# Rotating K and Q: halves swapped by TensorE through a permutation matrix, both products taken from PSUM by VectorE, the sum by GpSimd

## The chip, the cores and the metric

The kernel runs as one program on the 8 cores of one Trainium2 chip. Each core handles 256 of the 2048 tokens (every eighth one) and computes the keys and values of all 2048 itself. The metric is the device time of one execution in microseconds (us), taken at the slowest core; lower is better. The median of 3 runs of the kernel before is 342.4 us (340.92 to 343.74).

## The reference, cut to what matters

One transformer layer: attention with ternary-quantised weights, a residual and a layer norm, then a gated feed-forward with int8 weights, a residual and a layer norm. The change is in the first third, where q and k are projected and rotated:

```python
q = split_heads(_bitlinear(x, w_q))      # 16 heads of 32
k = split_heads(_bitlinear(x, w_k))
cos, sin = _rope_tables(t, HEAD_DIM)
q = _apply_rope(q, cos, sin)             # concat([x1*cos - x2*sin, x1*sin + x2*cos])
k = _apply_rope(k, cos, sin)
scores = einsum(q, k) * scale            # then causal mask, softmax, probs @ v
```

x1 and x2 are the two halves (16 and 16) of a head. The kernel writes the same as `x * cos + swap(x) * sin`, where `swap` exchanges the halves and the sign of the sine lies in the table.

## The kernel before, in words

**Stages.** `project_program` quantises the weights, projects V, K and Q, rotates K and Q, splits them into a high and a low part, sends K to DRAM and finds the largest score of every query. `attention_program` and `feed_forward_program` follow; the change does not touch them.

**Products.** `PRODUCTS` lists 36 projections in a fixed order: blocks of four, v0, v1, k0, q0, k1, v2, k2, k3, v3 (a letter and a block of 512 tokens; "k3,2" is the product of k3 for rows 256 to 383). Each makes 128x512 values (q: 128x256) in one PSUM bank by 12 matmuls: four slices of the inner dimension, called parts here, with three matmuls each (high by high, high by low, low by high). `NUMBER` is the place in that order; a product's bank is `NUMBER % 4`, so its bank must have been copied out four products earlier (`prod_copied`, in `multiply`).

**The rotation, before.** For rotated product u, numbered by `TURN`: ScalarE (ACT) copies the bank to `proj[u % 2]` (L522). VectorE (DVE) swaps the halves of it by a stream shuffle (L642, `turn`) and multiplies that by the sine (L650); GpSimd (POOL) multiplies `proj` by the cosine (L318, `by_cosine`), and for the six products of `SINE_BY_POOL` also does the sine (L324); DVE adds the two (L661, `add_parts`). ACT takes the high part (L534 for k, L528 for q; `high`), POOL the low part (L338, `low`), and SyncE (SP) stores both to DRAM (L229, L231). There are two buffers of each of `proj`, `turned` and `rotated`.

**Order.** Each engine has its own program, written out by hand, and they meet by semaphores. POOL's loop per product is: cosine of u, perhaps sine of u, then `low` of u-1. ACT's is: copy u, then `high` of u-1. DVE's, while product r is multiplied, is: shuffle and sine of product r-1, half of the maxima, the sum of r-1, the other maxima.

**Maxima.** 64 units, four heads each: scores of 128 keys against the core's queries, by matmuls (L433) and a mask matmul (L438) into two pairs of PSUM banks 4 to 7, folded by DVE into `run_max` (L669, L673). `BESIDE` says beside which product they are made; they stand between its parts. Before: v2,0 none, v2,1 five, v2,2 five, v2,3 six, the eight products of k2 and k3 four each, v3,1 sixteen. The first one waits for `q_diag`, the queries laid out per head, which ACT fills by `clear_diagonal` (L541) and `place_queries` (L551, two after product k1,2 and two after k1,3).

**The end of the stage.** After the last maximum (`max_ready` = 64) SP loads the queries again in 12 DMAs (L284), behind the loads of the first keys (L98), which wait until the last rotated K has been stored. Attention begins with the matmul of L841, which needs these DMAs.

**Weights.** Twelve slices of weights are quantised ahead of the products; each needs a full fp32 matmul `mean_magnitudes` (L380), two PSUM operations by DVE (L619, L621), a product by POOL (L296) and a copy by ACT (L495). ACT's program takes `copy_values` of v1,0 and v1,1 behind slice 8, and of v1,2 and v1,3 behind slice 9.

Of the kernel before, what the change touches and what calls it, by code (L numbers as in the profile page):

```python
# [5 lines left out]
ALU = mybir.AluOpType  # L6
# [9 lines left out]
P = 128  # L16
# [45 lines left out]
SINE_BY_POOL = [u for u, (kind, b, g) in enumerate(ROTATED) if kind == "k" and (b == 2 and g % 2 or b == NB - 1)]  # L62
# [6 lines left out]
BESIDE.update({("v", 2, 1): 5, ("v", 2, 2): 5, ("v", 2, 3): 6})  # L69
# [32 lines left out]
def project_program(nc, x_t, xq_t, w_t, rope, rope_q, hidden, parts, v_all, q_hi, q_lo, tail_rows, mask, ident16,  # L102
# [8 lines left out]
    with ExitStack() as ctx:  # L111
# [15 lines left out]
        hidden_t = sb("hidden_t", [P, STRIP], F32)  # L127
# [24 lines left out]
        turn_done, cos_done, rope_done = sem("turn_done"), sem("cos_done"), sem("rope_done")  # L152
        sin_by_dve, sin_by_pool = sem("sin_by_dve"), sem("sin_by_pool")
# [43 lines left out]
        with nc.Block() as block:  # L197
            @block.sync
            def _(sp):
# [16 lines left out]
                def load_rope(b):  # L216
                    if b < 2:

                        wait_low_tokens(sp, 1)
                    else:  # L220

                        sp.wait_ge(rope_done, TURN["k", b - 2, G - 1] + 1)
# [68 lines left out]
            def _(pool):  # L291
# [16 lines left out]
                def by_cosine(u):  # L308
                    w, table = tokens(u)
                    kind, b, _ = ROTATED[u]  # L310
                    pool.wait_ge(prod_copied, NUMBER[ROTATED[u]] + 1)
                    if kind == "q":
                        pool.wait_ge(rope_own_loaded, 16)
                    else:
                        pool.wait_ge(rope_loaded[b % 2], 16 * (b // 2 + 1))
# [5 lines left out]
                def by_sine(u):  # L321
                    w, table = tokens(u)
                    pool.wait_ge(turn_done, u + 1)
                    nc.gpsimd.tensor_tensor(turned[:, u % 2, 0:w], turned[:, u % 2, 0:w], table[:, 1, :],  # L324
                                            ALU.mult).then_inc(sin_by_pool, 1)
# [35 lines left out]
                for product in PRODUCTS:  # L361
                    u = TURN.get(product)
                    if u is not None:
                        by_cosine(u)
                        if u in SINE_BY_POOL:
                            by_sine(u)
# [961 lines left out]
```

## Time and profile before

| what | us |
|---|---|
| median of 3 runs | 342.4 |
| the profiled execution, device time | 344.49 |
| its slowest core, core 1: first to last instruction | 342.7 |
| its eight cores | 337.3 to 342.7 |
| VectorE busy / TensorE busy / ScalarE / GpSimd, core 1 | 240.8 / 285.7 / 147.5 / 129.2 |
| first rotated product copied (core 1) to first matmul of attention | 50.7 to 184.8 |

All rows are of one execution, and of core 1 where no other core is named. A row of the timeline gives the start, the duration, engine, line and operation; "x2" means two in a row merged; a square bracket gives the idle time ahead of it and what ended it. PE is TensorE. The ends of matmuls are modelled, so the distance from one start to the next is the price of one.

### The profile page before, as it was taken

The page shows a single profiled execution, that of the slowest core. Times are in us where ns is not written, and L with a number is a line of the kernel's source. Part 1 is how long each engine was busy: PE and PEld are TensorE (multiplying, and loading weights), DVE is VectorE, ACT ScalarE, POOL GpSimd, SP SyncE. Part 2 cuts the span into 40 slices and gives each one's busy share as a digit, 9 for nine tenths or more (in the row PEclk, how much of TensorE's full clock was granted, in tenths as well). Part 3 has the DMA queues.
Part 4 walks back from the last instruction along what each step waited for, and adds up shares of the span by engine and source line. Part 5 has one row for each costly group of instructions (what it writes and reads, how often), then busy time and mean ns, then how long its engine had stood idle before and what let it go on. Part 6 is the DMA issues. An engine that isn't in the chain of part 4 may idle for free. (4 is left out here: it accounts for less than half of the span.)

```text
span 342.7 us, 5359 instructions; the slowest of 8 cores (337.3 to 342.7 us)
## 1 busy us (share of the span) xinstructions
PE 285.7 (83%) x1988; PEld 216.7 (63%) x1988; DVE 240.8 (70%) x327; ACT 147.5 (43%) x247; POOL 129.2 (38%) x115
## 2 busy tenths in 40 slices
PE   0799999696389988897994997999989758999980
PEld 0377778575256666565773566666767347899970
DVE  0695789999999999995352599689899633551115
ACT  1875662266611131453243354456566043533320
POOL 2387476667610377884000043040311011442223
PEclk9999999989699999998597598799999896999996
DMA  6936431334340012295999399798600000000001
GB/s 87 304 131 142 165 123 64 123 122 147 127 154 2 0 64 92 92 233 228 202 203 214 91 262 263 208 254 202 139 3 3 0 0 0 2 0 2 0 3 61
DMA packets 19002, 38.65 MB, mean 113 GB/s; under 512 B 2336, under 2 KB 4384, under 8 KB 18848
## 3 DMA queue, kind: packets, MB, share of 16 engines
q1 hardware_dynamic: 18976, 38.31, 41.3%
q8 instruction: 16, 0.26, 0.3%
q14 instruction: 10, 0.08, 0.1%
HBM read 27.81 MB, written 8.91 MB: 107 GB/s over the span
## 5 line engine op out<-in xcount | busy, mean ns | idle before, releaser
L938 ACT ACTIVATE at_probs<-ps 128x1024 f32<-128x1024 f32 (+7 forms) x64 | 38.6, 624 | 30.5 <-PE ps L846 29.7
L962 DVE TENSOR_TENSOR at_acc<-at_probs,at_acc 128x960 f32<-128x960 f32 (+14 forms) x60 | 48.5, 809 | 4.2 <-ACT at_probs L938 0.4
L433 PE MATMUL ps<-q_diag,pj_k_hi 128*128 128x256 f32 (+8 forms) x100 | 31.5, 383 | 15.7 <-ACT q_diag L551 8.4
L673 DVE TENSOR_TENSOR pj_run_max<-ps,pj_run_max 128x960 f32<-128x960 f32 (+14 forms) x60 | 39.6, 683 | 6.9 <-PE ps L438 6.3
L433 PEld LDWEIGHTS ps<-q_diag,pj_k_hi 128*128 128x128 f32 x100 | 19.7, 207 | 23.1 <-ACT q_diag L551 8.8
L807 POOL TENSOR_TENSOR at_w_abs<-at_w_abs,at_w_scale 128x512 f32<-128x512 f32 x4 | 5.7, 1418 | 74.7 <-DVE at_w_abs L970 74.7
L318 POOL TENSOR_TENSOR pj_rotated<-pj_proj,pj_rope_t 128x512 f32<-128x512 f32 x16 | 22.9, 1432 | 26.7 <-ACT pj_proj L522 25.7
L395 PE MATMUL ps<-wv_hi,xt_hi 128*128 128x512 f32 x64 | 30.7, 480 | 2.0 <-DVE wv_lo L627 2.0
L395 PE MATMUL ps<-xt_hi,wk_hi 128*128 128x512 f32 x64 | 29.1, 454 | 3.9 <-ACT pj_proj L522 3.9
L1233 DVE SCALAR_TENSOR_TENSOR v_all<-ps,s_gu,v_all 128x256 f32<-128x256 f32 x16 | 7.7, 483 | 31.7 <-PE ps L1136 30.1
L661 DVE TENSOR_TENSOR pj_rotated<-pj_rotated,pj_turned 128x512 f32<-128x512 f32 (+1 forms) x20 | 27.8, 1390 | 2.7 <-POOL pj_turned L324 2.3
L1112 POOL TENSOR_TENSOR ff_fuse_lo<-v_all,ff_fuse_hi 128x256 fp32r<-128x256 f32 x16 | 15.0, 936 | 37.2 <-ACT ff_fuse_hi L1188 37.2
L395 PE MATMUL ps<-wv_hi,xt_lo 128*128 128x512 f32 x64 | 26.0, 406 | 0.0
L395 PE MATMUL ps<-wv_lo,xt_hi 128*128 128x512 f32 x64 | 26.0, 406 | 0.0
L395 PE MATMUL ps<-xt_lo,wk_hi 128*128 128x512 f32 x64 | 25.7, 402 | 0.0
L338 POOL TENSOR_TENSOR pj_k_lo<-pj_rotated,pj_k_hi 128x512 fp32r<-128x512 f32 x16 | 20.9, 1309 | 12.3 <-ACT pj_k_hi L534 12.3
L395 PE MATMUL ps<-xt_hi,wk_lo 128*128 128x512 f32 x64 | 25.6, 399 | 0.0
L296 POOL TENSOR_TENSOR v_all<-v_all,pj_run_max 128x512 f32<-128x512 f32 x12 | 17.2, 1433 | 19.2 <-DVE v_all L621 19.2
L862 PE MATMUL ps<-at_probs,v_all 128*32 128x256 f32 (+15 forms) x512 | 24.1, 309 | 0.0
L841 PE MATMUL ps<-q_diag,xt_hi 100*128 100x256 f32 x80 | 17.2, 348 | 7.8 <-DMA q_diag<-q_lo 5.0
L522 ACT ACTIVATE pj_proj<-ps 128x512 f32<-128x512 f32 (+1 forms) x20 | 10.9, 546 | 26.3 <-PE ps L395 26.3
L514 ACT ACTIVATE v_all<-ps 128x512 f32<-128x512 f32 x16 | 9.1, 592 | 28.3 <-PE ps L395 28.2
(163 smaller groups left out, 704.4 us busy)
## 6 DMA issues: line engine op xcount, KB each, us to landing
parts<-pj_k_hi SPq DMA_DIRECT2D x16, 256.0 KB, 2.0
parts<-pj_k_lo SPq DMA_DIRECT2D x16, 256.0 KB, 2.1
xt_hi<-parts SPq DMA_DIRECT2D x15, 256.0 KB, 5.8
xt_lo<-parts SPq DMA_DIRECT2D x15, 256.0 KB, 6.5
v_all<-w_t SPq DMA_DIRECT2D x12, 256.0 KB, 7.9
x_raw<-x_t SPq DMA_DIRECT2D x6, 512.0 KB, 4.9
w_i<-w_ffn SPq DMA_DIRECT2D x4, 768.0 KB, 7.7
wk_hi<-parts SPq DMA_DIRECT2D x9, 256.0 KB, 4.7
```

The costliest lines, as they stand in the source:

```text
L296: nc.gpsimd.tensor_tensor(w_abs[:, n % 4, :], w_abs[:, n % 4, :], w_sign[:, n % 4, :], ALU.mult).then_inc(quant_done, 1)
L318: nc.gpsimd.tensor_tensor(rotated[:, u % 2, 0:w], proj[:, u % 2, 0:w], table[:, 0, :], ALU.mult).then_inc(cos_done, 1)
L338: nc.gpsimd.tensor_tensor(to, rotated[:, u % 2, 0:w], hi.bitcast(F32), ALU.subtract).then_inc(split_lo, 1)
L395: last = nc.tensor.matmul(to, lhs, rhs, start=(k == 0 and n == 0), stop=(k == KC - 1 and n == 2))
L433: nc.tensor.matmul(to, keys, q_diag[:, g, n * heads:(n + 1) * heads, TQ - made:], start=True, stop=False)
L661: nc.vector.tensor_tensor(rotated[:, u % 2, 0:w], rotated[:, u % 2, 0:w], turned[:, u % 2, 0:w], ALU.add).then_inc(rope_done, 1)
L673: nc.vector.tensor_tensor(there, here, there, ALU.max).then_inc(max_taken, 1)
L841: nc.tensor.matmul(banks[:, h // 2, h % 2, :], k_slots[s % NS][0:NROW, h, (j % TB) * P:(j % TB + 1) * P], q_stack[0:NROW, g, h, :], start= ...
L862: last = nc.tensor.matmul(ps_y[rows, g % 2, 0, seen(e)], v_all[:, j, g * P + h * HD:g * P + (h + 1) * HD], probs[:, e % PR, h, seen(e)], s ...
L938: nc.scalar.activation(to, here[:, :, :, seen(e)], ACT.Exp, scale=SCALE).then_inc(exp_done, 1)
L962: nc.vector.tensor_tensor(a, p, a, ALU.add).then_inc(added, 1)
L1112: nc.gpsimd.tensor_tensor(fuse_lo[:, o % 2, :], fuse[:, o % 2, :], fuse_hi[:, o % 2, :].bitcast(F32), ALU.subtract).then_inc(fuse_lo_done, 1)
```

## The change

TensorE swaps the halves: `swap_rows`, a 128x128 permutation made once by a stream shuffle of the identity, is multiplied with `proj` in fp32 into PSUM bank 3 (`swap_halves`), after the second part of the next product. DVE multiplies the product's own bank by the cosine and bank 3 by the sine; POOL adds. Bank 3 is thereby taken from the products, which use three banks (`bank_of`). The maxima stand four to each product of v2, and `place_queries` moves one product earlier.

```diff
+RING = 3
+TURN_BANK = RING
-BESIDE.update({("v", 2, 1): 5, ("v", 2, 2): 5, ("v", 2, 3): 6})
+BESIDE.update({("v", 2, i): 4 for i in range(4)})
+        def bank_of(r):
+            return r if r < TB else (r - TB) % RING
 # POOL
-                def by_cosine(u):
...
-                    at_least(pool, split_lo, u - 1)
-                    nc.gpsimd.tensor_tensor(rotated[:, u % 2, 0:w], proj[:, u % 2, 0:w], table[:, 0, :],
-                                            ALU.mult).then_inc(cos_done, 1)
+                def add_parts(u):
+                    w, _ = tokens(u)
+                    pool.wait_ge(cos_done, u + 1)
+                    pool.wait_ge(sin_done, u + 1)
+                    nc.gpsimd.tensor_tensor(rotated[:, u % 2, 0:w], rotated[:, u % 2, 0:w], turned[:, u % 2, 0:w],
+                                            ALU.add).then_inc(rope_done, 1)
 # PE
-                    at_least(pe, prod_copied, NUMBER[product] - 3)
+                    r = NUMBER[product]
+                    reused = max(n for n in range(r) if bank_of(n) == bank_of(r)) + 1
+                    at_least(pe, prod_copied, reused)
+                    at_least(pe, cos_done, sum(other in TURN for other in PRODUCTS[:reused]))
...
+                        if before is not None and k == 1:
+                            swap_halves(before)
+                def swap_halves(u):
...
+                    pe.wait_ge(prod_copied, NUMBER[ROTATED[u]] + 1)
+                    at_least(pe, sin_done, u)
+                    nc.tensor.matmul(ps[:, TURN_BANK, 0:w], swap_rows[:], proj[:, u % 2, 0:w], start=True,
+                                     stop=True).then_inc(swapped, 1)
 # ACT
-                    at_least(act, rope_done, u - 1)
+                    at_least(act, swapped, u - 1)
-                    if product in (("k", 1, 2), ("k", 1, 3)):
-                        place_queries(range(2 * i - 4, 2 * i - 2))
+                    if product in (("k", 1, 1), ("k", 1, 2)):
+                        place_queries(range(2 * i - 2, 2 * i))
 # DVE
-                    nc.vector.stream_shuffle(turned[:, u % 2, 0:w], proj[:, u % 2, 0:w], swap).then_inc(turn_done, 1)
...
+                    dve.wait_ge(prod_copied, r + 1)
...
+                    at_least(dve, split_hi, u - 1)
+                    at_least(dve, split_lo, u - 1)
+                    nc.vector.tensor_tensor(rotated[:, u % 2, 0:w], ps[:, bank_of(r), 0:w], table[:, 0, :],
+                                            ALU.mult).then_inc(cos_done, 1)
+                def by_sine(u):
+                    w, table = tokens(u)
+                    dve.wait_ge(swapped, u + 1)
+                    at_least(dve, rope_done, u - 1)
+                    nc.vector.tensor_tensor(turned[:, u % 2, 0:w], ps[:, TURN_BANK, 0:w], table[:, 1, :],
+                                            ALU.mult).then_inc(sin_done, 1)
```

On POOL, at products k0,0 to k0,3, the kernel before has (names: `pj_` is the prefix of this stage, what stands in brackets are the semaphores waited on):

```order
L318 TENSOR_TENSOR pj_rotated<-pj_proj,pj_rope_t 128x512 [waits pj_rope_loaded0,pj_prod_copied] x2
L338 TENSOR_TENSOR pj_k_lo<-pj_rotated,pj_k_hi 128x512 [waits pj_split_hi]
L318 TENSOR_TENSOR pj_rotated<-pj_proj,pj_rope_t 128x512 [waits pj_split_lo,pj_rope_loaded0,pj_prod_copied]
L338 TENSOR_TENSOR pj_k_lo<-pj_rotated,pj_k_hi 128x512 [waits pj_split_hi]
L318 TENSOR_TENSOR pj_rotated<-pj_proj,pj_rope_t 128x512 [waits pj_split_lo,pj_rope_loaded0,pj_prod_copied]
```

and the changed kernel, in the same place:

```order
L318 TENSOR_TENSOR pj_rotated<-pj_rotated,pj_turned 128x512 [waits pj_sin_done,pj_cos_done] x2
L332 TENSOR_TENSOR pj_k_lo<-pj_rotated,pj_k_hi 128x512 [waits pj_split_hi]
L318 TENSOR_TENSOR pj_rotated<-pj_rotated,pj_turned 128x512 [waits pj_sin_done,pj_cos_done]
L332 TENSOR_TENSOR pj_k_lo<-pj_rotated,pj_k_hi 128x512 [waits pj_split_hi]
L318 TENSOR_TENSOR pj_rotated<-pj_rotated,pj_turned 128x512 [waits pj_sin_done,pj_cos_done]
```

The cosine in front of each low part has become the sum, which waits for two operations of DVE where the cosine waited for ACT's copy.

On DVE, at the last two products of k1 and the first maxima, before:

```order
L642 STREAM_SHUFFLE pj_turned<-pj_proj 128x512 [waits pj_rope_done,pj_prod_copied]
L650 TENSOR_TENSOR pj_turned<-pj_turned,pj_rope_t 128x512 [waits pj_turn_done,pj_rope_loaded1]
L661 TENSOR_TENSOR pj_rotated<-pj_rotated,pj_turned 128x512 [waits pj_cos_done,pj_sin_by_dve]
L669 COPY pj_run_max<-ps 128x1024 [waits pj_max_ready] x2
L673 TENSOR_TENSOR pj_run_max<-ps,pj_run_max 128x4x240 [waits pj_max_taken,pj_max_ready] x2
```

and now:

```order
L655 TENSOR_TENSOR pj_rotated<-ps,pj_rope_t 128x512 [waits pj_split_hi,pj_split_lo,pj_rope_loaded1,pj_prod_copied]
L663 TENSOR_TENSOR pj_turned<-ps,pj_rope_t 128x512 [waits pj_rope_done,pj_swapped]
L655 TENSOR_TENSOR pj_rotated<-ps,pj_rope_t 128x512 [waits pj_split_hi,pj_split_lo,pj_rope_loaded1,pj_prod_copied]
L671 COPY pj_run_max<-ps 128x1024 [waits pj_max_ready] x2
L663 TENSOR_TENSOR pj_turned<-ps,pj_rope_t 128x512 [waits pj_rope_done,pj_swapped]
L675 TENSOR_TENSOR pj_run_max<-ps,pj_run_max 128x4x240 [waits pj_max_taken,pj_max_ready] x2
```

Three operations per product have become two, both reading `ps` (PSUM), and the last sine of k1 stands behind the first two maxima. The cosine waits for the low part of the product before the last (`pj_split_lo`).

On PE, in the middle of product k2,1 (the swap is that of k2,0), now:

```order
L387 MATMUL ps<-xt_hi,wk_hi 128x512
L387 MATMUL ps<-xt_lo,wk_hi 128x512
L387 MATMUL ps<-xt_hi,wk_lo 128x512
L423 MATMUL ps<-pj_proj,pj_swap_rows 128x512 [waits pj_sin_done,pj_prod_copied]
L441 MATMUL ps<-q_diag,pj_k_hi 128x320 [waits pj_max_taken]
L441 MATMUL ps<-q_diag,pj_k_hi 128x320
```

Before, the three matmuls of the part were followed by the unit of maxima at once:

```order
L395 MATMUL ps<-xt_hi,wk_hi 128x512
L395 MATMUL ps<-xt_lo,wk_hi 128x512
L395 MATMUL ps<-xt_hi,wk_lo 128x512
L433 MATMUL ps<-q_diag,pj_k_hi 128x320 [waits pj_max_taken]
L433 MATMUL ps<-q_diag,pj_k_hi 128x320
```

The swap has been put between the second part and the second unit; there are 20 such matmuls, one per rotated product.

## Rows read from the trace of the kernel before

**Rows 1.** The spans and granted clocks of the cores: core 1.

```profile
core 1: 342.7 us, clock 0.917
```

**Rows 2.** Busy time by windows: window, length, PE, PEld, DVE, ACT, POOL, clock, DMA.

```profile
80.00:100.00 20.00, 10.63 (x45) 6.98 (x44) 19.45 (x22) 9.59 (x14) 10.34 (x8) 0.83 0.47 170
...
160.00:170.00 10.00, 9.94 (x36) 7.46 (x36) 3.59 (x12) 2.85 (x3) 0.00 (x0) 0.51 0.76 169
```

**Rows 3.** The waits from 0 to 165 us: who waited for whom, total, times, longest.

```profile
PE ps L433 <- ACT q_diag L551: 8.4, 1, 8.4
...
PE ps L433 <- DVE pj_run_max L673: 6.3, 8, 1.9
```

**Rows 4.** Groups of instructions by line, 0 to 165 us: count, busy us, mean ns.

```profile
L661 DVE TENSOR_TENSOR pj_rotated<-pj_rotated,pj_turned 128x512 f32<-128x512 f32 (+1 forms) x20 | 27.8, 1390 | 2.7 <-POOL pj_turned L324 2.3
...
L338 POOL TENSOR_TENSOR pj_k_lo<-pj_rotated,pj_k_hi 128x512 fp32r<-128x512 f32 x16 | 20.9, 1309 | 12.3 <-ACT pj_k_hi L534 12.3
...
L650 DVE TENSOR_TENSOR pj_turned<-pj_turned,pj_rope_t 128x512 f32<-128x512 f32 x10 | 16.4, 1636 | 1.0
...
L324 POOL TENSOR_TENSOR pj_turned<-pj_turned,pj_rope_t 128x512 f32<-128x512 f32 x6 | 7.8, 1295 | 1.9 <-DVE pj_turned L642 1.9
```

**Rows 5.** Timeline of PE around one full fp32 matmul (two records, L380).

```profile
41.14 1.02 PE L380 MATMUL ps<-v_all,mean_of 128*128 128x512 f32 x2
41.59 0.79 PE L395 MATMUL ps<-wv_hi,xt_hi 128*128 128x512 f32 x1
42.22 0.40 PE L395 MATMUL ps<-wv_hi,xt_lo 128*128 128x512 f32 x1
42.45 0.39 PE L395 MATMUL ps<-wv_lo,xt_hi 128*128 128x512 f32 x1
```

**Rows 6.** Timeline of ACT where the first rotated product is copied.

```profile
43.58 1.06 ACT L514 ACTIVATE v_all<-ps 128x512 f32<-128x512 f32 x2
...
50.73 1.11 ACT L522 ACTIVATE pj_proj<-ps 128x512 f32<-128x512 f32 x2
```

**Rows 7.** Timeline of DVE: the last weight slice, and the first maxima.

```profile
47.44 0.68 DVE L619 SCALAR_TENSOR_TENSOR pj_run_max<-ps,pj_run_max 128x512 f32<-128x512 f32 x1
48.04 0.68 DVE L621 SCALAR_TENSOR_TENSOR v_all<-ps,v_all 128x512 f32<-128x512 f32 x1
...
95.26 2.35 DVE L669 COPY pj_run_max<-ps 128x1024 f32<-128x1024 f32 x2
```

**Rows 8.** Timeline of PE: starts of neighbouring parts with one unit of maxima between.

```profile
101.78 0.47 PE L395 MATMUL ps<-wv_hi,xt_hi 128*128 128x512 f32 x1
...
103.01 0.48 PE L395 MATMUL ps<-wv_hi,xt_hi 128*128 128x512 f32 x1
...
136.97 0.47 PE L395 MATMUL ps<-xt_hi,wk_hi 128*128 128x512 f32 x1
...
137.99 0.47 PE L395 MATMUL ps<-xt_hi,wk_hi 128*128 128x512 f32 x1
```

**Rows 9.** Timeline of PE, product v3,1: a wait, its second part, v3,2's first part.

```profile
154.94 0.39 PE L395 MATMUL ps<-wv_hi,xt_hi 128*128 128x512 f32 x1
...
158.13 0.39 PE L433 MATMUL ps<-q_diag,pj_k_hi 128*128 128x256 f32 x1 [1.95 <-DVE pj_run_max L673]
...
158.73 0.47 PE L395 MATMUL ps<-wv_hi,xt_hi 128*128 128x512 f32 x1
...
167.83 0.78 PE L395 MATMUL ps<-wv_hi,xt_hi 128*128 128x512 f32 x1
```

**Rows 10.** The same two parts on core 3.

```profile
158.44 0.47 PE L395 MATMUL ps<-wv_hi,xt_hi 128*128 128x512 f32 x1
...
164.62 0.47 PE L395 MATMUL ps<-wv_hi,xt_hi 128*128 128x512 f32 x1
```

**Rows 11.** Timeline of SP: last store of K, first key loads, loads of the queries.

```profile
159.81 0.32 SPq L231 DMA_DIRECT2D parts<-pj_k_lo  x1
161.92 1.55 SPq L98 DMA_DIRECT2D xt_lo<-parts  x3
...
168.04 5.20 SPq L284 DMA_DIRECT2D q_diag<-q_hi  x8
```

**Rows 12.** The first matmul of attention, core 1.

```profile
184.80 1.22 PE L841 MATMUL ps<-q_diag,xt_hi 100*128 100x256 f32 x4 [5.04 <-DMA q_diag<-q_lo]
```

**Rows 13.** Core 3: SP's first key loads, and the first matmul of attention.

```profile
161.62 1.54 SPq L98 DMA_DIRECT2D xt_lo<-parts  x3
...
180.94 1.23 PE L841 MATMUL ps<-q_diag,xt_hi 100*128 100x256 f32 x4 [5.34 <-DMA q_diag<-q_lo]
```

More of the change, by code:

```diff
@@ L60 @@
 TURN = {product: u for u, product in enumerate(ROTATED)}
-SINE_BY_POOL = [u for u, (kind, b, g) in enumerate(ROTATED) if kind == "k" and (b == 2 and g % 2 or b == NB - 1)]
+RING = 3
+TURN_BANK = RING
 MAXIMA = [(b * TB + j, 2 * a + n) for b in range(NB) for a in range(G // 2) for j in range(TB) for n in range(2)]
@@ L386, in part @@
                     out = slice(i * P, (i + 1) * P)
-                    to = ps[:, NUMBER[product] % 4, :]
+                    to = ps[:, bank_of(NUMBER[product]), :]
                     for n, (wp, xp) in enumerate(((0, 0), (0, 1), (1, 0))):
@@ L399, in multiply @@
                     kind, b, _ = product
-                    at_least(pe, prod_copied, NUMBER[product] - 3)
+                    r = NUMBER[product]
+                    reused = max(n for n in range(r) if bank_of(n) == bank_of(r)) + 1
+                    at_least(pe, prod_copied, reused)
+                    at_least(pe, cos_done, sum(other in TURN for other in PRODUCTS[:reused]))
+                    before = TURN.get(PRODUCTS[NUMBER[product] - 1])
                     pe.wait_ge(w_lo_done, KC * (1 + "vkq".index(kind)))
@@ L416, in multiply @@
                             step(g)
+                def swap_halves(u):
+                    w, _ = tokens(u)
+                    if u == 0:
+                        pe.wait_ge(swap_set, 1)
+                    pe.wait_ge(prod_copied, NUMBER[ROTATED[u]] + 1)
+                    at_least(pe, sin_done, u)
+                    nc.tensor.matmul(ps[:, TURN_BANK, 0:w], swap_rows[:], proj[:, u % 2, 0:w], start=True,
+                                     stop=True).then_inc(swapped, 1)
                 def max_unit(m):
@@ L513, in copy_values @@
                         act.wait_ge(w_lo_done, NW)
-                    nc.scalar.activation(v_all[:, b * TB + t, :], ps[:, r % 4, :], ACT.Copy).then_inc(prod_copied, 1)
+                    nc.scalar.activation(v_all[:, b * TB + t, :], ps[:, bank_of(r), :], ACT.Copy).then_inc(prod_copied, 1)
                 def copy(u):
@@ L519, in copy @@
                     act.wait_ge(prod_ready, r + 1)
-                    at_least(act, rope_done, u - 1)
-                    nc.scalar.activation(proj[:, u % 2, 0:w], ps[:, r % 4, 0:w], ACT.Copy).then_inc(prod_copied, 1)
+                    at_least(act, swapped, u - 1)
+                    nc.scalar.activation(proj[:, u % 2, 0:w], ps[:, bank_of(r), 0:w], ACT.Copy).then_inc(prod_copied, 1)
                 def high(u):
@@ L648, in turn @@
                         dve.wait_ge(rope_loaded[b % 2], 16 * (b // 2 + 1))
-                    dve.wait_ge(turn_done, u + 1)
-                    nc.vector.tensor_tensor(turned[:, u % 2, 0:w], turned[:, u % 2, 0:w], table[:, 1, :],
-                                            ALU.mult).then_inc(sin_by_dve, 1)
-                def add_parts(u):
-                    w, _ = tokens(u)
-                    by_pool = sum(v <= u for v in SINE_BY_POOL)
-                    if u in SINE_BY_POOL:
-                        dve.wait_ge(sin_by_pool, by_pool)
-                    else:
-                        dve.wait_ge(sin_by_dve, u + 1 - by_pool)
-                    dve.wait_ge(cos_done, u + 1)
-                    nc.vector.tensor_tensor(rotated[:, u % 2, 0:w], rotated[:, u % 2, 0:w], turned[:, u % 2, 0:w],
-                                            ALU.add).then_inc(rope_done, 1)
+                    at_least(dve, split_hi, u - 1)
[8 more added lines that the diff above has]
+                                            ALU.mult).then_inc(sin_done, 1)
                 def take_max(m):
@@ L682, in negate_maxima @@
                                             negate=True).then_inc(neg_done, 1)
+                dve.wait_ge(consts, 2)
+                nc.vector.stream_shuffle(swap_rows[:], ident[:], swap).then_inc(swap_set, 1)
                 for n in range(NW + 1):
@@ L701, in _ @@
                     if before is not None:
-                        turn(before)
+                        by_cosine(before)
                         kind, _, g = PRODUCTS[r - 1]
@@ L708, in _ @@
                     if before is not None:
-                        add_parts(before)
+                        by_sine(before)
                     for m in units[half:]:
```

32 lines of the change are left out of this document (8 added, 24 removed).

## The prediction

> **What bounds the kernel now.** I read the spans of the cores first [rows 1], then the busy time by windows: from 80 to 100 us DVE is busy 19.45 of 20 us and PE only 10.63, and from 160 to 170 PE is busy but at a granted clock of 0.51, which is the lower of its two levels (1.2 GHz) for nearly the whole stretch [rows 2]. Then the waits: PE stood still 8.4 us for `place_queries`, and 6.3 us in eight pieces for maxima that DVE took late [rows 3]. So the stage of projections is DVE's from the first rotated product to about 155 us. Last the groups: DVE's sum takes 1390 ns in the mean and its sine 1636 [rows 4]; DVE's weight step with one operand in PSUM takes 0.68 and the next starts 0.60 later [rows 7]. The stage ends for attention by a chain of transfers: last K stored at 159.8, key loads from 161.9, query loads from 168.0, first matmul at 184.8 after 5.04 us of waiting for them [rows 11, 12]. What the change is worth is therefore read at two times, the last store of K and the last maximum.
>
> **What it removes and adds.** Away from DVE: 20 sums (27.8 us), the sines (16.4 us for the ten wide ones it did), 20 shuffles. Onto DVE: 16 pairs of PSUM multiplies of 512 columns at 0.60 start to start, 19.2 us, and 4 pairs of half the width, some 3 us. Away from POOL: 20 cosines and 6 sines; onto it 20 sums. The busy sum of DVE falls by well over 20 us, but a sum of busy time is not time; what counts is who is late next.
>
> The new multiply (PSUM by SBUF into SBUF) is not in the trace. Its nearest row is L621, same operands and width, 0.68; the far rows are 0.60 (a start-to-start distance) and 1.64 (the old sine, both inputs in SBUF). I take 0.62 to the next start and 0.68 to its end. POOL's sum is not in the trace either: nearest are L324 with 1295 ns and L338 with 1309 in the mean [rows 4]; I take 1.27 to the next start; the upper end is 1.5, the lower 1.2.
>
> What the old rows show is that DVE with two SBUF inputs is slow here (1390 and 1636 ns) and with one PSUM input it is not (680, while POOL works). The Trainium skill says this as a rule: on the page "SBUF — State Buffer", section "Who interferes with whom", a DVE instruction with two SBUF inputs contends with a GpSimd instruction that reads SBUF, and one with at most one SBUF input does not. By that rule both multiplies are free of POOL and the sum below holds; by the old mean of 1390 they would add 0.7 each and every turn of the ring below would be 1.4 longer.
>
> The swap is a full fp32 matmul of 128x512. Its price is that of L380: from 41.14 to 42.22 less one spacing of 0.23 (42.22 to 42.45) is 0.85 us [rows 5]. 16 of them and 4 of half width: 15.3 us onto PE, nine of them behind the first maximum.
>
> **The ring of POOL and DVE, first product to first maximum.** The cosine of u+1 writes the buffer that `low(u-1)` reads, and `low(u-1)` stands on POOL behind the sum of u, which waits for the sine of u. So one turn is cosine 0.62, sine 0.68, hop 0.08, sum 1.27, low 1.27, hop 0.05: 4.0 us. For q, at half width, and with one low part of tokens (0.62) between cosine and sine, I estimate 3.0 to 3.5. PE needs 12 x 0.23 + 0.85 = 3.6 a product, so PE is not the bound here, the ring is.
>
> Start: with three banks, v1,3 must wait for the copy of v1,0, which ACT makes from 43.58 on [rows 6]; PE would have begun at 41.99, so it begins 2.2 late. The last `mean_magnitudes` comes 2.2 late, at 46.9 to 47.9, where DVE took it at 47.44 [rows 7]: 0.5 reaches the chain. ACT's first copy moves from 50.73 to about 51.3, the cosine of k0,0 to 52.05. k0,1 follows by PE's own pace at 55.0 (its swap ends 56.5), k0,2 at 59.9 (behind sum and low), then turns of 4.0, 4.0 for k0,3 and q0,0, 3.5 and twice 3.0 to q0,3, 3.0 to k1,0, 3.4 to k1,1, 4.0 and 4.0: the cosine of k1,3 at 91.8, ended at 92.4. The first maximum stood at 95.26 [rows 7]; it now stands at 92.4 if its matmul is there. That one waits for `place_queries`, which now ends at some 88.6 (ACT copies k1,2 at 85.9, then 2.1 us), so it is. Gain here 2.9 us. But PE had by then done v2,0 and part of v2,1; now it has done two parts of v2,0. The wait of 8.4 was partly cover, and 2.7 us of products lie open.
>
> **From the first maximum to v3,1, by PE.** PE is the bound here, because DVE has some 17 us of maxima and 0.6 of sine beside v2, and less later. The first maximum is taken at 93.55. A part and a unit together take 1.23 us at 416 columns (101.78 to 103.01) and 1.02 at 448 in one bank (136.97 to 137.99) [rows 8]; wider ones in proportion up to 1.34. v2: 16 slots are 20.4, of which 17.0 are left behind the first maximum. k2: 16 slots of 1.19 to 1.11, 18.4, and three swaps, 2.55. k3: 16.2 and four swaps, 3.4. v3,0: 12 x 0.23 and one swap, 3.55. Sum 61.1; for waits of PE in between I leave 1.0 of the 6.3 [rows 3]. v3,1 begins at 155.65; before it was 154.94 [rows 9]. So the 2.9 us gained are given back to the nine swaps (7.65 us) and the open products. In k3 the ring with two maxima inside (0.08 + 1.27 + 1.27 + 0.05 + 0.62 + 0.55 + 0.55 + 0.62 = 5.0) is as long as PE's product (4.05 + 0.85 = 4.9): no reserve.
>
> **v3,1 and the end.** Before, PE waited 1.95 us in v3,1 for DVE, and at the lower clock it went from part two at 158.73 to v3,2 at 167.83, 9.1 us; core 3, with the same wait, kept its clock and took 158.44 to 164.62, 6.2 us [rows 9, 10]. Now the sine of k3,3 is done when v3,1 begins, so the wait goes and with it, I expect, the fall of the clock. v3,1 takes 8.3 (four groups of 2.06): last maximum at about 164, 4 us earlier than on core 1. The last K: sine of k3,3 ends at 155.0, sum 156.35, low of k3,2 157.6, low of k3,3 158.9, stored from 159.2, 0.6 earlier than 159.81 [rows 11]. Key loads begin 0.6 earlier; the query loads no longer wait for the last maximum but for the issue of these loads, 161.3 and three sets of loads of some 1.6 each (the first took 1.55), 166.1, 1.9 earlier than 168.04. The first matmul of attention moves by something between 0.6 and 1.9, since the DMA queues carry both; I take 1.4. From there nothing changes. 344.49 - 1.4 = 343.1 for an execution like the profiled one; that stood 2.1 above the median of 342.4, so the median comes to 341.0. A gain of over 1%, which a measurement of this kernel can about tell from none, would be below 339.0.
>
> **Rivals.** (a) The transfers gain more. Core 3, where the last maximum was not late, began attention 19.3 us behind its key loads [rows 13], core 1 22.9 us [rows 11, 12]. If that is what the late query loads cost, the key loads at 161.3 give 180.6, 4.2 earlier: 338.2. Against it: cores share the memory, and all eight would ask at once. (b) The clock falls all the same in v3,1: three groups in 9.1 us in place of 6.2 and one before them, some 4 us, last maximum at 168 as before; the query loads are as late as before and about nothing is gained: 342.2. The trace has this on one of the two cores shown. The Trainium skill, "TensorE: Matmul & The Clock Gate", section "A second HAM failure mode: psum-queue depth-cycling", says that short idles between groups of matmuls can make the clock swing; here the 6.3 us of waits for maxima before 155 us lay at a full clock, so I give it no stage of its own, and by the rule the time would be that of (b). (c) Slower: the ring is longer than I add up. It decides from k0,2 to k1,3 (ten turns) and again in k3 (four). If the sum takes 1.5 and each hop 0.15 more, a turn is 0.55 longer: ten turns 5.5, and in k3, where there is no reserve, four turns 2.2; 341.0 + 7.7 = 348.7. For it: POOL's means of 1295 and 1309 ns lie above my 1.27, and q's turns hold two-SBUF operations of DVE. It decides as soon as a turn exceeds 4.3 us, where the gain of the first stretch is spent. (d) The change doesn't relieve DVE: the multiplies take the old 1390 ns; a turn is 5.4, fourteen turns 20 us: 360. Against it stand all rows with a PSUM input.
>
> **How the numbers follow.** Forecast 0.40, (a) 0.24, (b) 0.16, (c) 0.18, (d) 0.02. Faster than 339.0: (a) and a little of the forecast's own spread, 0.28. Slower than 345.8: (c) mostly and (d), 0.19. Within 1%: 0.53. The forecast's own range is 339.5 to 343. The range reaches to 337.0 for (a) and to 346.5 for the short end of (c).
>
> **What would show it.** In the profile after: swap matmuls 0.85 us apart from their successors; multiplies of DVE at 0.68; cosines 4.0 us apart in k0 and k1; first maximum at 92 to 93; PE almost without waits from there to v3,1, which begins near 155.6; clock 1.00 from 160 to 165 on most cores; last store near 159; attention near 183.4 on the slowest core. The prediction is wrong if turns exceed 4.3 us, if v3,1 begins after 158, or if attention begins before 181 or after 186.

## The result, and the profile after

The changed kernel is slower. Its median is 350.06 us (347.99 to 357.48, five runs) against 342.60 (340.92 to 343.96, five runs) of the kernel before on the same chip. The ratio is 1.0185 with an interval of 1.0154 to 1.0215, some 6.3 us; that is clearly slower, but not clearly by 2%. One of the five runs, 357.48 us, fell in a slower state, in which the cores of one die are granted a lower clock, and all ratios here leave such runs out. The predicted time was 341.0, the range 337.0 to 346.5. The profiled execution took 350.28 us; before it took 344.49.

The cores come first. The page and the view of the cores say of the changed kernel:

```profile
span 348.2 us, 5433 instructions; the slowest of 8 cores (340.6 to 348.2 us)
...
PE 295.3 (85%) x2028; PEld 221.1 (63%) x2028; DVE 205.0 (59%) x295; ACT 148.4 (43%) x247; POOL 115.9 (33%) x109
...
core 1: 341.8 us, clock 0.943
core 2: 348.2 us, clock 0.928
```

Core 1, of which every row ahead of the prediction but core 3's was taken, is faster than before [rows 1], by 0.9 us. Core 2 is now the slowest, and it is 6.4 us behind core 1. DVE is busy for 35.8 us less than it was (205.0 on core 2, before 240.8 on core 1). So two questions stand: what went wrong on core 2, and why did 35.8 us of relief buy so little elsewhere.

The groups of core 2 from 0 to 165 us (count, busy us, mean ns, idle time ahead and what ended it) show that the single operations of the rotation cost what was forecast:

```profile
L675 DVE TENSOR_TENSOR pj_run_max<-ps,pj_run_max 128x960 f32<-128x960 f32 (+14 forms) x52 | 37.6, 743 | 6.3 <-PE ps L446 5.4
L655 DVE TENSOR_TENSOR pj_rotated<-ps,pj_rope_t 128x512 f32<-128x512 f32 x16 | 11.0, 690 | 26.3 <-POOL pj_k_lo L332 21.0 <-POOL q_lo L332 4.0 <-ACT pj_proj L530 1.3
L663 DVE TENSOR_TENSOR pj_turned<-ps,pj_rope_t 128x512 f32<-128x512 f32 x16 | 10.9, 684 | 1.5 <-PE ps L423 1.4
```

Cosine and sine take 0.69 us, where the sum and the sine before took 1.39 and 1.64 [rows 4]. The row of the cosine also says what it waits for: 21.0 us for POOL's low part of K. From k0,2 to k1,3 the two multiplies and POOL take turns, so POOL stands still while they run, and these rows alone don't show what they would cost beside it. Two rows of DVE and the two of POOL that ran beside them, same core, do:

```profile
37.62 1.37 DVE L635 TENSOR_TENSOR wk_lo<-v_all,wk_hi 128x512 fp32r<-128x512 f32 x1 [0.60 <-ACT wk_hi L503]
...
126.02 0.68 DVE L655 TENSOR_TENSOR pj_rotated<-ps,pj_rope_t 128x512 f32<-128x512 f32 x1
```

```profile
37.17 1.28 POOL L302 TENSOR_TENSOR v_all<-v_all,pj_run_max 128x512 f32<-128x512 f32 x1 [5.08 <-DVE v_all L629]
...
125.93 2.54 POOL L311 TENSOR_TENSOR xt_lo<-x_raw,xt_hi 128x512 fp32r<-128x512 f32 x2
```

The cosine, with one operand in PSUM, takes 0.68 us although POOL works; L635, with both in SBUF, takes 1.37 beside POOL, and 0.69 at 53.71, where POOL stands still. The rule of the Trainium skill weighed in the prediction ("SBUF — State Buffer", "Who interferes with whom") says the same: two SBUF inputs of DVE contend with a POOL instruction that reads SBUF, one does not. These rows agree with it.

DVE's timeline of core 2, the cosines of k0,0, k0,2, k0,3 and q0,0 and the first maximum:

```profile
54.31 0.68 DVE L655 TENSOR_TENSOR pj_rotated<-ps,pj_rope_t 128x512 f32<-128x512 f32 x1
...
62.55 0.69 DVE L655 TENSOR_TENSOR pj_rotated<-ps,pj_rope_t 128x512 f32<-128x512 f32 x1 [2.80 <-POOL pj_k_lo L332]
...
66.64 0.69 DVE L655 TENSOR_TENSOR pj_rotated<-ps,pj_rope_t 128x512 f32<-128x512 f32 x1 [2.80 <-POOL pj_k_lo L332]
...
70.72 0.42 DVE L655 TENSOR_TENSOR pj_rotated<-ps,pj_rope_own 128x256 f32<-128x256 f32 x1 [2.79 <-POOL pj_k_lo L332]
...
96.46 2.35 DVE L671 COPY pj_run_max<-ps 128x1024 f32<-128x1024 f32 x2
```

A turn of the ring is 66.64 - 62.55 = 4.09 us; 4.0 was forecast. But the first cosine stands at 54.31, not at 52.05. The windows of core 2 (columns as in [rows 2]) show a lower clock ahead of it:

```profile
46.00:48.00 2.00, 2.00 (x6) 1.56 (x5) 1.78 (x3) 0.00 (x0) 1.30 (x2) 0.50 0.07 12
...
80.00:100.00 20.00, 19.66 (x85) 13.87 (x84) 9.53 (x14) 12.46 (x18) 9.58 (x10) 1.00 0.32 118
100.00:120.00 20.00, 20.00 (x113) 14.35 (x112) 17.51 (x18) 2.82 (x5) 3.35 (x3) 1.00 0.20 66
...
160.00:170.00 10.00, 9.17 (x56) 7.04 (x55) 5.27 (x17) 5.50 (x5) 3.76 (x3) 1.00 0.41 151
```

Three things are to be seen. From 46 to 48 us PE runs at 0.50, the lower of its two levels (1.2 GHz). From 80 to 100 DVE is busy 9.53 us where it was 19.45 [rows 2], and PE has gone from 10.63 to 19.66. From 160 to 170 the clock is 1.00 where it was 0.51 [rows 2]: the fall in v3,1 is gone. PE's timeline of core 2 at product v1,3, and at the first part of v3,1 and of v3,2:

```profile
44.48 0.50 PE L387 MATMUL ps<-wv_hi,xt_hi 128*128 128x512 f32 x1 [2.04 <-ACT v_all L522]
...
48.90 1.05 PE L372 MATMUL ps<-v_all,mean_of 128*128 128x512 f32 x2
...
160.31 0.39 PE L387 MATMUL ps<-wv_hi,xt_hi 128*128 128x512 f32 x1
...
168.64 0.47 PE L387 MATMUL ps<-wv_hi,xt_hi 128*128 128x512 f32 x1
```

and of core 1 at v1,3:

```profile
42.68 0.50 PE L387 MATMUL ps<-wv_hi,xt_hi 128*128 128x512 f32 x1 [1.75 <-ACT v_all L522]
...
45.58 1.02 PE L372 MATMUL ps<-v_all,mean_of 128*128 128x512 f32 x2
```

and of core 6 at v1,3, with its window from 46 to 48 us:

```profile
44.34 0.50 PE L387 MATMUL ps<-wv_hi,xt_hi 128*128 128x512 f32 x1 [2.01 <-ACT v_all L522]
```

```profile
46.00:48.00 2.00, 2.00 (x9) 1.34 (x8) 1.64 (x3) 0.59 (x1) 1.31 (x2) 1.00 0.25 25
```

All three wait for the copy of v1,0, as forecast. Core 1 keeps its clock and needs 2.9 us for the product. On core 2 the clock falls behind the wait, and the product takes 4.4. Core 6 waits as long and begins the product within 0.2 us of core 2, but keeps its clock. Its first cosine stands at 52.62, core 2's at 54.31: the fall costs core 2 some 1.5 to 1.7 us. The rest of core 2's distance to core 1 was there before the fall, since core 1 could begin v1,3 at 42.68.

The stage's end. SP's timeline of core 2 (last store of K, first key load that waits for it, loads of the queries), and the first matmul of attention:

```profile
164.35 0.32 SPq L237 DMA_DIRECT2D parts<-pj_k_lo  x1
167.41 1.60 SPq L99 DMA_DIRECT2D xt_lo<-parts  x3
...
172.54 6.29 SPq L290 DMA_DIRECT2D q_diag<-q_hi  x8
...
192.12 1.22 PE L845 MATMUL ps<-q_diag,xt_hi 100*128 100x256 f32 x4 [12.51 <-DMA q_diag<-q_lo]
```

Against [rows 11, 12] the last store is 4.5 us later, and attention 7.3 later. PE waits 12.51 us for the queries where it waited 5.04. Core 1 has these points at 160.98 and 185.34. Its windows over the transfers, before (first row) and after, read the same in their last two columns:

```profile
164.00:184.00 20.00, 15.36 (x79) 12.05 (x78) 7.95 (x12) 6.64 (x7) 0.00 (x0) 0.84 1.07 211
```

```profile
164.00:184.00 20.00, 11.69 (x73) 9.22 (x71) 7.12 (x9) 6.65 (x7) 0.00 (x0) 0.89 1.05 209
```

The DMA queues were as busy before as after: a share of 1.07 and 1.05, at the same 210 GB/s. On core 1 the way from the last store to attention is as long as before (24.4 us, before 25.0); what has grown is the part of it for which PE has nothing left to do.

Reading the same four points off the timelines of all cores gives the table that the experiments are judged by. Each value is the mean over the 8 cores of one profiled execution; in brackets the latest core. "Start" is the first rotating operation on DVE; the other columns are the stretches from there to the first maximum, on to the last store of K, and on to the first matmul of attention.

| kernel | start | to first maximum | to last store | to attention | attention begins |
|---|---|---|---|---|---|
| before | 50.9 (51.9) | 43.8 | 64.6 | 23.8 | 183.1 (184.8) |
| after | 51.7 (54.3) | 42.0 | 67.9 | 25.3 | 186.9 (192.1) |

So 0.8 us was lost at the start, 1.8 gained up to the first maximum, 3.3 lost behind it and 1.5 in the transfers: 3.8 in the mean. On the slowest core of each it was +2.8, -1.6, +3.3 and +2.8: 7.3. Of that, 1.8 came back behind attention's start (348.2 - 192.1 is 156.1, before 342.7 - 184.8 is 157.9), in a part that the change doesn't touch.

### The profile page after: what moved, and what is told of

It is laid out like the page before. It is cut to its first block and busy times, and to the rows that moved or that the text cites. A ratio compares the mean times of both kernels' runs of the same rounds, so it can differ in the third digit from the quotient of the medians.

```text
span 348.2 us, 5433 instructions; the slowest of 8 cores (340.6 to 348.2 us)
## 1 busy us (share of the span) xinstructions
PE 295.3 (85%) x2028; PEld 221.1 (63%) x2028; DVE 205.0 (59%) x295; ACT 148.4 (43%) x247; POOL 115.9 (33%) x109
## 5 line engine op out<-in xcount | busy, mean ns | idle before, releaser
L942 ACT ACTIVATE at_probs<-ps 128x1024 f32<-128x1024 f32 (+7 forms) x64 | 38.6, 624 | 35.4 <-PE ps L850 34.7
L318 POOL TENSOR_TENSOR pj_rotated<-pj_rotated,pj_turned 128x512 f32<-128x512 f32 (+1 forms) x20 | 23.5, 1177 | 60.2 <-DVE pj_turned L663 60.2
L387 PE MATMUL ps<-xt_hi,wk_hi 128*128 128x512 f32 x64 | 31.1, 486 | 0.0
L1116 POOL TENSOR_TENSOR ff_fuse_lo<-v_all,ff_fuse_hi 128x256 fp32r<-128x256 f32 x16 | 15.0, 937 | 37.2 <-ACT ff_fuse_hi L1192 37.2
L655 DVE TENSOR_TENSOR pj_rotated<-ps,pj_rope_t 128x512 f32<-128x512 f32 x16 | 11.0, 690 | 26.3 <-POOL pj_k_lo L332 21.0
L387 PE MATMUL ps<-xt_lo,wk_hi 128*128 128x512 f32 x64 | 25.3, 395 | 0.0
L387 PE MATMUL ps<-xt_hi,wk_lo 128*128 128x512 f32 x64 | 25.3, 395 | 0.0
L441 PEld LDWEIGHTS ps<-q_diag,pj_k_hi 128*128 128x128 f32 x100 | 18.7, 188 | 10.1 <-issue 3.4
L423 PE MATMUL ps<-pj_proj,pj_swap_rows 128*128 128x512 f32 (+1 forms) x40 | 19.6, 573 | 3.9 <-DVE pj_turned L663 3.6
L845 PEld LDWEIGHTS ps<-q_diag,xt_hi 100*128 100x128 f32 x80 | 12.6, 221 | 16.1 <-DMA q_diag<-q_lo 12.7
```

What stands on the lines that cost most here:

```text
L318: nc.gpsimd.tensor_tensor(rotated[:, u % 2, 0:w], rotated[:, u % 2, 0:w], turned[:, u % 2, 0:w], ALU.add).then_inc(rope_done, 1)
L387: last = nc.tensor.matmul(to, lhs, rhs, start=(k == 0 and n == 0), stop=(k == KC - 1 and n == 2))
L423: nc.tensor.matmul(ps[:, TURN_BANK, 0:w], swap_rows[:], proj[:, u % 2, 0:w], start=True, stop=True).then_inc(swapped, 1)
L441: nc.tensor.matmul(to, keys, q_diag[:, g, n * heads:(n + 1) * heads, TQ - made:], start=True, stop=False)
L845: nc.tensor.matmul(banks[:, h // 2, h % 2, :], k_slots[s % NS][0:NROW, h, (j % TB) * P:(j % TB + 1) * P], q_stack[0:NROW, g, h, :], start= ...
L942: nc.scalar.activation(to, here[:, :, :, seen(e)], ACT.Exp, scale=SCALE).then_inc(exp_done, 1)
```

## The experiments

e1, e8 and e11 are edits of the kernel before, all others of the changed kernel. Ratios are against the kernel before on the same chip. Where an edit multiplies the swap in one pass, the swapped half is rounded: to bf16 in e4 and e6 (there the copy of the product, `proj`, too), to TensorE's one-pass fp32 format in e9.

**e1: three banks alone, in the kernel before.**

```diff
+def bank_of(r):
+    return r if r < TB else (r - TB) % 3
...
-                    to = ps[:, NUMBER[product] % 4, :]
+                    to = ps[:, bank_of(NUMBER[product]), :]
```

> The kernel before, with products in three banks instead of four and nothing else changed. Theory (the three banks and the late v1,3 put the whole rotation back by about a microsecond and more on cores whose weights come late): 343.5 to 345, product v1,3 begins some 2 us later, and the first rotated product is copied 0.5 to 2 us later. Rival (the banks cost nothing, the loss is all in what stands behind the last store of K): within 0.5 us of before, 342 to 343.

344.76 us, ratio 1.0031 (0.9996 to 1.0066). The start moves to 52.7 in the mean, latest 53.9; the stretches are 43.5, 64.7 and 23.5. PE's timeline and the window 45 to 48 us of its core 1:

```profile
44.02 0.55 PE L399 MATMUL ps<-wv_hi,xt_hi 128*128 128x512 f32 x1 [2.04 <-ACT v_all L519]
...
48.46 1.02 PE L384 MATMUL ps<-v_all,mean_of 128*128 128x512 f32 x2
```

```profile
45.00:48.00 3.00, 3.00 (x8) 2.30 (x8) 2.32 (x4) 0.48 (x1) 2.30 (x3) 0.54 0.23 61
```

The wait comes from the third bank alone, without any new work, and on two cores of this kernel too (1 and 4) the clock falls behind it. The three stretches behind the start are as long as before, within 0.3 us. In this kernel the late start cost the whole only 0.3%, less than can be told from nothing: attention begins 1.3 us later in the mean (184.4 against 183.1).

**e3: the mend of it. v1 keeps four banks; three begin with k0.**

```diff
-            return r if r < TB else (r - TB) % RING
+            return r % 4 if r < 2 * TB else (r - 2 * TB) % RING
```

> The changed kernel, with product v1,3 in bank 3, which no swap needs yet, so that it need not wait for the copy of v1,0. If the late start matters: first cosine about 0.5 us earlier on cores like core 1 and 2 us earlier on those like core 2, time 347 to 348.5. Rival: the spread of the cores is that of their loads, and nothing changes, 349 to 350.

345.30 us, ratio 1.0075 (1.0046 to 1.0105): 1.1 of the 1.85% gone by one line, more than was expected of it. Start 50.3 (latest 51.7); stretches 42.1, 67.9, 24.6. Window of its core 1:

```profile
45.00:48.00 3.00, 3.00 (x13) 2.15 (x12) 3.00 (x6) 1.42 (x3) 2.31 (x3) 1.00 0.00 0
```

Thirteen matmuls where e1 had eight in the same 3 us. Of all kernels profiled here, the six whose v1 has three banks have their latest start at 53.7 to 55.5 us, the eight with four banks at 51.3 to 52.7.

**e2: the low part ahead of the sum on POOL.**

```diff
-                    if u is not None:
-                        add_parts(u)
                     if pending is not None:
                         low(pending)
+                    if u is not None:
+                        add_parts(u)
```

> The changed kernel, with POOL's low part of product u-1 ahead of the sum of u. Theory A (the ring cosine, sine, sum, low part sets the turn, and one low part more stands ahead of the last store of K): turns fall from 4.09 us to PE's 3.6, first maximum 3 to 4 us earlier, last store of K 1.3 to 4 us earlier, attention and the end as much: 345 to 347. Theory B (PE's nine swaps behind the first maximum are the price, and the ring costs nothing): first maximum earlier, but last store within 1 us, since PE catches nothing up: 348 to 350.

341.84 us, ratio 0.9966 (0.9939 to 0.9994), although it starts late (52.2, latest 54.4). Both expectations were too slow: the first maximum came nearer by 4.8 us and not 3 to 4, and the second stretch shrank as well. The first stretch is 37.2 in place of 42.0, the second 66.5 in place of 67.9. The cosines of k0,2 and k0,3 on its core 1:

```profile
55.34 0.69 DVE L655 TENSOR_TENSOR pj_rotated<-ps,pj_rope_t 128x512 f32<-128x512 f32 x1 [1.32 <-ACT pj_proj L530]
...
58.96 0.69 DVE L655 TENSOR_TENSOR pj_rotated<-ps,pj_rope_t 128x512 f32<-128x512 f32 x1 [1.32 <-ACT pj_proj L530]
```

A turn is 3.62 us, PE's pace, and the wait is for the copy of the product, not for POOL. The ring was made by the order of two instructions: `low(u-1)` needs nothing of product u, but stood behind a sum that does.

**e4: the swap in one pass (proj and permutation in bf16).**

```diff
-        proj = sb("proj", [P, 2, BLK], F32)
+        proj = sb("proj", [P, 2, BLK], BF16)
...
-                    nc.tensor.matmul(ps[:, TURN_BANK, 0:w], swap_rows[:], proj[:, u % 2, 0:w], start=True,
+                    nc.tensor.matmul(ps[:, TURN_BANK, 0:w], swap16[:], proj[:, u % 2, 0:w], start=True,
```

> The changed kernel, with the copy of the product and the permutation in bf16, so that the swap is one pass of TensorE and not four (the swapped half is rounded to bf16, which changes the output a little). It takes 0.62 us from each of 16 swaps and 0.3 from each of 4. Theory B (PE is the bound behind the first maximum): nine swaps, 5.6 us less there, less what the ring of POOL and DVE then holds back: last store 2 to 5 us earlier, 344 to 347. Theory A (the ring is the bound there too): under 1 us, 348 to 349.5.

347.66 us, ratio 1.0119 (1.0078 to 1.0160). Start 52.3 (latest 55.5), stretches 40.6, 68.0, 25.1: ahead of the first maximum 1.4 us are gained, behind it nothing. The time lies between the ranges of the two theories; the stretch behind the first maximum is what tells them apart. The waits of core 1 from 92 to 158 us, after:

```profile
DVE pj_rotated L655 <- POOL pj_k_lo L332: 12.6, 7, 2.8
...
PE ps L441 <- DVE pj_run_max L671: 0.4, 1, 0.4
```

and in e4:

```profile
DVE pj_rotated L656 <- POOL pj_k_lo L333: 12.7, 7, 2.8
...
PE ps L442 <- DVE pj_run_max L676: 2.9, 6, 0.6
PE ps L442 <- DVE pj_run_max L672: 2.8, 1, 2.8
```

In the changed kernel PE stands still for 0.4 us in all here, so by the profile PE is the bound. Take its nine swaps down to one pass, and PE waits 5.7 us for DVE, which waits for POOL as long as ever. Two bounds lie side by side, and a busy share of 20.00 in 20 shows only one of them.

**e5 and e6: low part first and four banks for v1; e6 with the one-pass swap as well** (the edits above, put together).

> Both mends at once: the low part ahead of the sum, and v1,3 in bank 3. Theory (ring and start are two causes in series, and their gains add): first cosine at 50 to 52 us on all cores and no stretch at the lower clock there, first maximum 37 us later, last store 66.5 us after that, slowest core's attention near 180: 338 to 340. Rival (the spread of the first cosine is that of the weight loads, and only the ring mattered): as with the low part first alone, 341 to 342.

> The same with the bf16 swap of one pass, which is rounded. With the ring out of the way TensorE should now be the bound behind the first maximum, where the cheap swap alone gained nothing (67.9 us from first maximum to last store with and without it): that stretch falls from 66.5 to 61 to 64 us, and the time is 2 to 5 us below the run before it. Rival (DVE's maxima or the ring still hold it): the stretch stays at 65 or more and the time within 1 us.

e5: 339.73 us, ratio 0.9901 (0.9871 to 0.9930); start 51.4, stretches 37.3, 66.5, 24.1. e6: 330.85 us, ratio 0.9646 (0.9611 to 0.9681); start 50.5, stretches 34.7, 61.1, 23.8. With the ring gone, the same cheaper swap that bought nothing in e4 buys 66.5 - 61.1 = 5.4 us behind the first maximum, nine swaps at 0.6, and 2.6 ahead of it. So the time fell by 8.9 us, where 2 to 5 were expected. Waits of core 1 of e6, 85 to 146 us:

```profile
DVE pj_run_max L676 <- PE ps L447: 7.5, 20, 1.5
...
PE ps L442 <- DVE pj_run_max L672: 0.5, 1, 0.5
```

Now DVE waits for PE, and PE for hardly anything: a single bound.

**e7 and e8: the queries' loads ahead of two of the key loads**, in the changed kernel and in the one before.

```diff
-                load_keys(sp, 2, parts, k_slots, k_loaded)
-                load_keys(sp, 3, parts, k_slots, k_loaded)
...
+                load_keys(sp, 2, parts, k_slots, k_loaded)
+                load_keys(sp, 3, parts, k_slots, k_loaded)
```

> The changed kernel, with SP issuing the 12 loads of the queries ahead of the key loads of the third and fourth slot. Theory (transfers alone stand between the last store of K and attention: 0.77 MB less per slot ahead of the queries): attention begins some 15 to 19 us behind the last store in place of 24 to 28, and the time falls by 4 to 7 us, to 342 to 345. Rival (attention then waits for the keys it needs third): less than 2 us.

> The kernel before, with the same order of the loads. Its last maximum comes at 168, 8 us behind the last store of K, where the changed kernel has it far earlier. If early maxima are of use to the changed kernel only where the query loads wait for them, this one gains less than the changed one: attention 18 to 21 us behind the last store, 338 to 341. Rival: it gains as much, 4 to 7 us, 336 to 339.

e7: 343.46 us, ratio 1.0013 (0.9982 to 1.0045). Start and two stretches as in the changed kernel (51.8, 42.0, 67.9), then 20.4 to attention in place of 25.3. e8: 343.74 us, ratio 1.0021 (0.9997 to 1.0046), 23.8 as before: nothing is gained, where both expectations had a gain. SP's timeline of core 1, e7, with the first matmul of attention:

```profile
163.09 0.32 SPq L237 DMA_DIRECT2D parts<-pj_k_lo  x1
165.38 1.46 SPq L99 DMA_DIRECT2D xt_lo<-parts  x3
167.55 6.18 SPq L287 DMA_DIRECT2D q_diag<-q_hi  x8
...
184.31 1.20 PE L844 MATMUL ps<-q_diag,xt_hi 100*128 100x256 f32 x4 [6.00 <-PEq L202]
```

and e8:

```profile
159.22 0.32 SPq L231 DMA_DIRECT2D parts<-pj_k_lo  x1
161.46 1.53 SPq L98 DMA_DIRECT2D xt_lo<-parts  x3
168.43 5.65 SPq L281 DMA_DIRECT2D q_diag<-q_hi  x8
```

In e7 the queries are asked for 4.5 us behind the last store; in the changed kernel 6.7 (core 1) and 8.2 (core 2). In e8 they can't come sooner, since the last maximum of that kernel is only taken at 168.4. So the change did free the query loads; SP's order then kept them behind loads that attention's first matmul doesn't need.

**e10 and e11: the two small edits.** e10 is the changed kernel with the old numbers of maxima beside v2; e11 the kernel before with the new numbers and with `place_queries` one product earlier.

```diff
-BESIDE.update({("v", 2, i): 4 for i in range(4)})
+BESIDE.update({("v", 2, 1): 5, ("v", 2, 2): 5, ("v", 2, 3): 6})
```

> The changed kernel, with the maxima of v2 again none, five, five and six. PE does all of v2,0 before the first maximum, so the open products lie ahead of it. Theory (PE is the bound from there, and so many parts behind the first maximum cost): first maximum no later than now plus 1 us, stretch to the last store 1.5 to 2.5 us shorter, time 347 to 348.5. Rival (the two trade off evenly): 348.5 to 350.

> The kernel before, with two of the change's edits alone: maxima four to each product of v2, and the queries placed one product earlier. DVE reaches its first maximum no earlier, since it still makes the last sum of k1 first. Theory (these edits are worth nothing by themselves): 341.5 to 344. Rival (they help the old kernel as well): 339.5 to 341.

e10: 348.37 us, ratio 1.0158 (1.0102 to 1.0213), overlapping the changed kernel's. Stretches 43.6 and 66.1 in place of 42.0 and 67.9: the first maximum comes 1.6 later, and what follows is 1.8 shorter. e11: 346.28 us, ratio 1.0120 (1.0078 to 1.0161), with 43.0, 68.8 and 24.0. Waits of its core 1 from 85 to 160 us:

```profile
PE ps L433 <- ACT q_diag L551: 6.8, 1, 6.8
...
PE ps L433 <- DVE pj_run_max L669: 4.4, 1, 4.4
```

In the changed kernel an earlier first maximum is a bare trade: PE does the same products before or behind it. In the old kernel, where DVE was late, PE now waits twice, with v2 not yet multiplied, and 4.2 us are lost behind the first maximum for 0.8 gained ahead of it. Neither expectation had this kernel slower than before.

**e12 and e9: all mends together**, first with the exact fp32 swap, then with the one-pass swap.

> As e9, but with the full fp32 swap, so that nothing is rounded. Theory: 339.7 of the run with the first two mends, less 4 to 5 us for the transfers: 334 to 336; the difference to e9 is the price of nine swaps, 5 to 9 us.

> Low part first, v1,3 in bank 3, query loads ahead of two slots of key loads, and the swap in fp32r, one pass and rounded less than bf16. Theory: the gains stand in series, 331 for the first two with a cheap swap and 4 to 5 us less for the transfers: 325 to 328. Rival (with everything early the transfers of all eight cores meet and nothing more is gained): 329 to 331.

e12: 336.25 us, ratio 0.9820 (0.9775 to 0.9865); start 50.7, stretches 37.1, 66.5, 21.5. e9: 329.28 us, ratio 0.9604 (0.9564 to 0.9644); start 50.8, stretches 34.6, 61.2, 20.7. Both beat both kernels. The 7.0 us between them are the price of the exact swap: 2.5 us of it lie ahead of the first maximum, 5.3 behind it and 0.8 in the transfers, and some of that comes back behind attention's start. The new order of the loads made the transfers 3.1 us shorter than in e6, but the whole only 1.6 us (4 to 5 were expected); what takes up the rest, behind attention's start, stays open.

## Why the prediction was wrong, point by point

The forecast of an execution like the profiled one was 343.1 us with attention at 183.4; it was 350.28 and 192.12. Along the slowest core the 8.7 us at attention's start are made up as follows.

| stretch | forecast | core 1 | core 2 |
|---|---|---|---|
| first cosine | 52.05 | 50.97 | 54.31 |
| to first maximum | 40.35 | 42.09 | 42.15 |
| to last store of K | 66.8 | 67.92 | 67.89 |
| to attention | 24.2 | 24.36 | 27.77 |
| attention begins | 183.4 | 185.34 | 192.12 |

On core 2 the start is 2.3 us over the forecast, the first stretch 1.8, the second 1.1 and the transfers 3.6. "From there nothing changes" missed as well, the other way: from attention's start to the end of the execution it was 158.2 us, where 159.7 was forecast.

**The start is the step that failed first.** "0.5 reaches the chain" took the wait for the third bank at its own length and at a full clock. On core 1 the clock stayed full, and the start came earlier than forecast, because its wait ended earlier (42.68). On cores 0 and 2 the clock fell behind the wait. Core 2 began v1,3 at 44.48, near the 44.2 of the forecast, and had its first cosine 2.3 us late; some 1.6 of that is the clock, by core 6. The prediction had the mechanism in its hands: rival (b) is a clock that falls behind a wait of PE of 2 us, but it was asked only of v3,1, where a wait went, and not of v1,3, where one was added. The rule of the Trainium skill cited there ("TensorE: Matmul & The Clock Gate", "A second HAM failure mode: psum-queue depth-cycling") tells of frequent short idles between groups of matmuls that make the clock swing. The trace agrees in part: at v1,3 it is a single idle, with 0.50 behind 2.04 us on core 2 and behind 2.02 on core 0, but 1.00 behind 2.01 on core 6. e3 shows the price of wait and fall together, 1.1% of the time.

**One core stood for eight.** Every term was added up on core 1, the slowest before. The metric is the slowest core, and an event that strikes some cores in an execution moves it from one core to another. This turned 1.9 us of error on core 1 (185.34 against 183.4) into 8.7.

**The ring was right, its length a little short.** On core 2 a turn took 4.09 us against 4.0, q's turns 3.94, 3.05 and 3.07 against 3.5, 3.0 and 3.0, and k1,0 to k1,1 took 3.75 against 3.4. These differences add up to 1.8 us over the products up to the first maximum. Rival (c) stands nearest by its time, 348.7, but wanted turns of over 4.3 us; it wasn't the cause.

**From the first maximum on: nearly right in size, incomplete in reason.** Forecast 66.8, measured 67.9. v3,1 began 63.9 us behind the first maximum against 63.25, and the tail from there to the last store was 4.0 against 3.55. The prediction said that PE bounds this stretch and remarked that in k3 the ring is as long as PE's product. e2, e4 and e6 show that over the whole stretch the two bounds are about equally long: 1.4 us for freeing the ring alone, nothing for freeing PE alone, 6.8 for both. (e6 also has four banks for v1; e5 has them with the exact swap and is at 66.5 like e2, so they play no part here.)

**v3,1 was right.** No long wait, clock 1.00, 8.33 us against 8.3, last maximum on core 1 at 165.2 against about 164. It bought little: on core 2 the last maximum was taken at 168.6, and SP came to the query loads only at 172.54.

**The transfers.** The forecast was 24.2 us behind the last store; core 1 had 24.36, core 2 had 27.77. So the later store was passed on in full, and on cores 0 and 2 the transfers took 3 us more on top, the largest single term of the error. Rival (a), that early query loads make this shorter, fell as the change stands. e7 shows why: the queries were asked for behind three more sets of key loads, on queues that were full. With the order turned it is 20.4. Why the transfers of these two took 3 us longer stays open. Lateness alone isn't it: core 6 stored its last K at 162.40, 0.7 us ahead of core 0, and took 24.1 us where core 0 took 27.2. Nor is it the rate at the end: from the first query load to attention core 2 moved 208 GB/s like core 1, and needed 19.6 us for it, core 1 17.7. No run tells the causes apart.

**The small edits** were costed as "2.7 us of products lie open" against an earlier maximum. e10 shows that trade as even (1.6 against 1.8).

So the terms that failed on the slowest core are the start (2.3 us), the ring (1.8), the stretch of the two bounds (1.1) and the transfers (3.6). Beside them stands a question not asked. The forecast counted what the ring costs and accepted it; that a swap of two lines on POOL takes the ring away is what separates 350 us from 342. Left untried: the two small edits of e11 apart from each other.

## What to carry to other kernels

When an operation moves to an engine that runs in order, ask of each instruction behind it whether it needs the new one. A low part that needed nothing stood behind a sum that waits for another engine, and closed a ring. An engine that hardly ever waits isn't thereby the only bound: make it cheaper in an experiment, and see whether a second one of the same length appears.

A wait added to TensorE costs more than its length on the cores where the clock falls behind it, and the metric takes the slowest core. Put such a wait where it isn't on the way to the stage's first result, or avoid it, as one line in `bank_of` did.

A wait taken away lets a transfer start only as early as the queue's order allows; look what stands ahead of it.

## What the hardware showed that was not expected

One wait of about 2 us at the same instruction leaves the clock at 1.00 on one core and is followed by 0.50 on another: in the same execution 2.01 us on core 6, 2.02 on core 0. Which cores are struck changes from kernel to kernel (0 and 2 after, 1 and 4 in e1; four of the eight in e2). With the wait gone (e3, e5) every core stayed at 1.00 there.

Behind the fall a matmul of 512 columns went from 0.23 us start to start to 0.43. The exact fp32 swap of the same width takes 0.85, against 0.23 for one pass. A VectorE operation of 128x512 with one operand in PSUM took 0.68 to 0.69 us whether GpSimd worked or not. With both operands in SBUF it took 0.69 beside an idle GpSimd and 1.37 when it began beside a working one. Where it began first (core 2, at 47.11 and 51.19), it kept 0.67 to 0.68, and GpSimd's product took 1.59 in place of 1.28. GpSimd's own sum of two SBUF operands took 1.29.
